# A two-layer cross-attention and expert kernel: first weights in two halves on two DMA queues, matmuls of zeros, another split of the expert work over the engines, and a new order

## The edit

- The first weights (`wk`, `wq` of layer 0) are loaded in two halves of columns. ScalarE's queue now issues x, the constants, the first columns of `wq` and the query table; SyncE's queue issues the rest.
- The selection matrices are built by ScalarE instead of VectorE; ScalarE also takes the absolute values of the feed-forward weights, where GpSimd multiplied by the sign.
- The repeats of MAX matmuls (WM) are gone. WD is a matmul of a zero 128x128 bf16 tile with 512 columns into a PSUM region that is free at that place; 48 of them stand in ORDER, twelve between the output rows of attention 1 (OP.1.1) and the transposes ahead of the experts (T.3), nine after the last D1.
- Experts: relu, square and high part on ScalarE, the low part (HL) on VectorE, the gates on GpSimd (with a power of -1 for the reciprocal). VectorE waits for the gates at the third unit.
- ORDER is new throughout; its end is shown.

```
-    "UP.9 LD.units4 PV.1.3.2 PV.1.3.3 OF.1.0 E.1.2 WM.18 E.1.3 op.1.0 OF.1.1 op.1.1 OP.1.0 WM.23 WM.12 OP.1.1 WM.13 N.3 T.3 "
-    "U1.0 RT U1.1 WM.11 U1.2 D1.0 GATE U1.3 D1.1 WM.19 U1.4 U1.5 D1.2 WM.14 D1.3 U1.6 D1.4 WM.3 U1.7 D1.5 QP.1.1 U1.8 D1.6 U1.9 "
-    "D1.7 D1.8 D1.9 "
...
+    "SC.1.3.2 PV.1.2.2 PV.1.2.3 OF.1.0 SC.1.3.3 PV.1.3.0 PV.1.3.1 PV.1.3.2 PV.1.3.3 QP.1.1 E.1.2 E.1.3 op.1.0 OF.1.1 op.1.1 "
+    "OP.1.0 UP.9 OP.1.1 WD.2 WD.38 WD.5 N.3 WD.45 WD.9 WD.3 WD.12 KP.1.1 WD.22 WD.25 WD.46 WD.40 WD.11 T.3 U1.0 U1.1 HL.0 HL.1 "
+    "U1.2 HL.2 U1.3 D1.0 RT GATE D1.1 U1.4 HL.3 D1.2 HL.4 U1.5 D1.3 U1.6 HL.5 HL.6 D1.4 D1.5 U1.7 HL.7 U1.8 D1.6 U1.9 HL.8 D1.7 "
+    "HL.9 D1.8 D1.9 WD.33 WD.17 WD.13 WD.26 WD.18 WD.44 LD.units4 WD.31 WD.23 WD.41 "
 )
...
+        elif kind == "WD":
+            region = min(until, key=until.get)
+            uses[e] = (region, count.get(region, 0))
...
+        def first_columns(eng, w):
+
+            eng.dma_start(w_att[:, W[w], :, 0:P], d[f"l0_w{w}"][:, 0:P].rearrange("(k p) n -> p k n", p=P)).then_inc(w_first[w], 16)
...
-            weight(0, "k")
+            first_columns(sp, "k")
             load(ctx_t[:, :, :], d["ctxT"].rearrange("(k p) n -> p k n", p=P), ctx_in)
-            load(x[:, :, :], d["x"].rearrange("(t p) n -> p t n", p=P), x_in)
-            load(consts[:, :], d["consts"], cols_in)
             load(tab_k[:, :, :], d["tab_k"], tabk_in)
-            weight(0, "q")
-            load(tab_q[:, :, :], d["tab_q"], tabq_in)
             load(mask8[:, :], d["mask8"], mask_in)
+            other_columns("k")
             weight(0, "v")
+            other_columns("q")
             load(rows[:, :, :], d["rows"].partition_broadcast(P), rows_in)
             for name in LOADS[:STAGES]:
...
-                for _ in range(repeats[key]):
-                    mm = pe.matmul(o, q_op[half, g, t * P:(t + 1) * P], k_op[half, key_group(l, g), :], start=True, stop=True)
-                filled(mm, key)
...
-                        pe.wait_ge(h1_last_ok, 1)
+                        pe.wait_ge(h1_ok, UNITS)
...
-                    pe.matmul(ps[:, 6, :], junk[:, 0, 0:P], junk[:, 0, :], start=True, stop=True)
+                    pe.matmul(ps[:, 6, :], idle[:, :], idle[:, :].unsqueeze(1).to_broadcast([P, S // P, P]), start=True, stop=True)
...
+                if kind == "WD":
+
+                    pe.matmul(before(e), idle[:, :], idle[:, :].unsqueeze(1).to_broadcast([P, S // P, P]), start=True, stop=True)
+                elif kind == "kp":
...
+            act.dma_start(x[:, :, :], d["x"].rearrange("(t p) n -> p t n", p=P)).then_inc(x_in, 16)
+            act.dma_start(consts[:, :], d["consts"]).then_inc(cols_in, 16)
+            first_columns(act, "q")
+            act.dma_start(tab_q[:, :, :], d["tab_q"]).then_inc(tabq_in, 16)
...
+            def selections():
+
+                act.wait_ge(sel_zero, 1)
+                s = sel[:, :, :, :].rearrange("p s i (a k d) -> p s i a k d", a=2, k=4)
+                src = ident[:, :].rearrange("p (i a d) -> p i a d", a=2, i=IN_BATCH)
+                for which, blocks in ((KHI, (0, 1)), (KLO, (2,)), (QHI, (0, 2)), (QLO, (1,))):
+                    for k in blocks:
+                        ins = act.copy(s[:, which, :, :, k, :], src)
+                ins.then_inc(sel_ok, 1)
+                act.copy(ident_b[:, :], ident[:, :]).then_inc(ident_b_ok, 1)
+
...
+                    act.wait_ge(signs_ok, j + 1)
+                    act.activation(buf[:, :], buf[:, :], ACT.Abs).then_inc(abs_ok, 1)
...
                     wait_full(act, e)
-                    if n >= 2:
-
-                        act.wait_ge(sq_ok, n - 1)
-                    elif n == 0:
+                    if n == 0:
 
                         act.wait_ge(pv_done, 2 * BATCHES * KT)
                     drained(act.activation(raw1[:, n % 2, :, :], view(e)[:, 0, :].rearrange("p (f n) -> p f n", f=UT), ACT.Relu), e)
+                    wait_free(act, e)
+                    if n >= 2:
+
+                        act.wait_ge(h1_ok, n - 1)
+                    act.activation(sq1[:, n % 2, :, :], raw1[:, n % 2, :, :], ACT.Square).then_inc(sq_ok, 1)
...
+                elif kind == "HL":
                     n = a[0]
-                    wait_free(dve, e)
-                    if n >= 2:
-
-                        dve.wait_ge(h1_ok, n - 1)
-                    if n == UNITS - 1:
-                        dve.wait_ge(sq_ok, n)
-                    dve.tensor_tensor(sq1[:, n % 2, :, :], raw1[:, n % 2, :, :], raw1[:, n % 2, :, :], ALU.mult).then_inc(sq_ok, 1)
+                    dve.wait_ge(h1_hi_ok, n + 1)
+                    dve.tensor_tensor(hid1[:, 1, n % 2, :, :], sq1[:, n % 2, :, :], hid1[:, 0, n % 2, :, :].bitcast(F32), ALU.subtract).then_inc(h1_ok, 1)
                 elif kind == "D1":
                     n = a[0]
                     if n < UNITS - 1:
                         wait_full(dve, e)
...
+                    if n == SHARED:
+                        dve.wait_ge(gate_done, 1)
...
-                    if n == UNITS - 3:
-
-                        dve.wait_ge(h1_hi_ok, UNITS)
-                        u = UNITS - 1
-                        dve.tensor_tensor(hid1[:, 1, u % 2, :, :], sq1[:, u % 2, :, :], hid1[:, 0, u % 2, :, :].bitcast(F32), ALU.subtract).then_inc(h1_last_ok, 1)
...
-                elif kind == "U1":
-                    n = a[0]
-                    if n == UNITS - 1:
-
-                        continue
-                    pool.wait_ge(h1_hi_ok, n + 1)
-                    pool.tensor_tensor(hid1[:, 1, n % 2, :, :], sq1[:, n % 2, :, :], hid1[:, 0, n % 2, :, :].bitcast(F32), ALU.subtract).then_inc(h1_ok, 1)
...
+                elif kind == "GATE":
+
+                    pool.wait_ge(exp_ok, 1)
+                    pool.wait_ge(top_ok, 1)
+                    link(pool.tensor_scalar(g_w[:, :, 2:3], g_w[:, :, 1:2], 1.0, 1.0, ALU.add, ALU.mult))
+                    link(pool.tensor_tensor(g_w[:, :, 2:3], g_w[:, :, 2:3], minus[:, :, :], ALU.pow))
+                    link(pool.tensor_scalar(g_w[:, :, 2:3], g_w[:, :, 2:3], tanhg[:, 3:4], 1.0, ALU.mult, ALU.mult))
+                    link(pool.tensor_tensor(g_w[:, :, 3:4], g_w[:, :, 1:2], g_w[:, :, 2:3], ALU.mult))
+                    for t in range(QT):
+                        for j in range(2):
+                            ins = pool.tensor_scalar(hot[:, t, j, :], cols[:, C_IOTA:C_IOTA + EXPERTS], top_f[:, t, j:j + 1], g_w[:, t, 2 + j:3 + j], ALU.is_equal, ALU.mult)
+                    link(ins)
+                    pool.tensor_tensor(gate[:, :, SHARED:UNITS], hot[:, :, 0, :], hot[:, :, 1, :], ALU.add).then_inc(gate_done, 1)
...
-                    pool.wait_ge(signs_ok, j + 1)
-                    link(pool.tensor_tensor(buf[:, :], buf[:, :], (w1_s, w2_s)[j][:, :, :].bitcast(F32).rearrange("p k n -> p (k n)"), ALU.mult))
+                    pool.wait_ge(abs_ok, j + 1)
```

More of the change, by code:

```diff
@@ L110, in plan_all @@
     return [tuple(int(v) if v.isdigit() else v for v in step.split(".")) for step in ORDER.split()]
[L113 to L121, removed]
 def key_group(l, g):
@@ L156, in regions_of @@
                 keys = [(*e, t) for t in range(QT)]
+            elif kind == "D0":
+                keys = [("D0", t) for t in range(QT) if e[1] == 0]
             for key in keys:
@@ L160, in regions_of @@
                 until[region] = place[emptied_by(key)]
+                if kind == "v":
+                    until[region] = max(until[region], place[(*e[:3], KT // 2 - 1)])
         elif kind == "PV" and e[3] == 0:
             use(("O", e[1], e[2]), "G")
+        elif kind == "WD":
+            region = min(until, key=until.get)
+            uses[e] = (region, count.get(region, 0))
     return uses
@@ L231, in bass_flamingo @@
         junk = sb("junk", [P, 2, S], BF16)
+        idle = sb("idle", [P, P], BF16)
         max_q = sb("max_q", [P, 2, HEADS * QT])
@@ L249, in bass_flamingo @@
         g_w = sb("g_w", [P, QT, 4])
-        hot = sb("hot", [P, 2, EXPERTS])
+        hot = sb("hot", [P, QT, 2, EXPERTS])
+        minus = sb("minus", [P, QT, 1])
         gate = sb("gate", [P, QT, UNITS])
@@ L262, in bass_flamingo @@
         plan = plan_all()
-        uses, repeats = regions_of(plan), repeats_of(plan)
+        uses = regions_of(plan)
         def wait_full(eng, key):
@@ L289, in bass_flamingo @@
         w_in = {w: sem(f"w{w}_in") for w in "kqvo"}
+        w_first = {w: sem(f"w{w}_first") for w in "kq"}
         W = {w: j for j, w in enumerate("kqvo")}
@@ L305, in bass_flamingo @@
         pv_done = sem("pv_done")
-        signs_ok, sizes_ok, masks_ok = sem("signs_ok"), sem("sizes_ok"), sem("masks_ok")
+        signs_ok, abs_ok, sizes_ok, masks_ok = sem("signs_ok"), sem("abs_ok"), sem("sizes_ok"), sem("masks_ok")
         thi_ok, tlo_ok = sem("thi_ok"), sem("tlo_ok")
@@ L311, in bass_flamingo @@
         unit_ok, unit_hi_ok = sem("unit_ok"), sem("unit_hi_ok")
-        h1_last_ok = sem("h1_last_ok")
```

(61 more changed lines are left out.)

## The program it belongs to

```
x  [4, 512, 256] f32, ctx [4, 512, 256] f32, 16 heads of 16, softmax over 512 keys
x = x + tanh(g_xattn[0]) * attention0(layernorm(x), ctx)     # rotary q and k, key mask, token mask
x = x + tanh(g_ffn[0])   * ffn0(layernorm(x))                # 256 -> 1024 -> 256, weights alpha * sign(w), gelu
x = x + tanh(g_xattn[1]) * attention1(layernorm(x), ctx)     # pair mask [512, 512]
x = x + tanh(g_ffn[1])   * experts(layernorm(x))

def experts(x):                                              # 8 experts, top 2, and one shared
    logits = x @ w_router.T
    weight, idx = top_k(softmax(logits), 2); weight /= sum(weight)
    moe    = sum over the 2 chosen e: weight_e * (square(relu(x @ w1[e].T)) @ w2[e].T)   # 256 -> 256 -> 256
    shared = square(relu(x @ ws1.T)) @ ws2.T                 # 256 -> 512 -> 256
    return shared + moe
```

## The kernel as it stood

| | before |
|---|---|
| median of 3 executions | 185.37 us (184.0 to 186.32) |
| profiled execution: its own time, span of its slowest core | 183.45 us, 181.7 us |
| spans of the 8 cores in it | 176.6 to 181.7 us |
| mean granted TensorE clock of the 8 cores | 0.943 to 0.981 |
| busy in the span: TensorE, VectorE, ScalarE, GpSimd | 160.4, 106.2, 86.0, 84.9 us |

### Its profile

One profiled execution on the slowest core, in us unless ns is written; L12 is line 12 of the kernel. 1 busy time (PEld: TensorE's weight loads), 2 busy tenths in 40 slices (PEclk: granted clock), 3 DMA queues, 4 the chain that ended last, 5 costly groups with the idle time before them and its releaser, 6 DMA issues.

```text
span 181.7 us, 2998 instructions; the slowest of 8 cores (176.6 to 181.7 us)
## 1 busy us (share of the span) xinstructions
PE 160.4 (88%) x1046; PEld 105.8 (58%) x1046; DVE 106.2 (58%) x285; ACT 86.0 (47%) x128; POOL 84.9 (47%) x63
## 2 busy tenths in 40 slices
PE   7619997989989999898898899999999499989993
PEld 2116834646545455797465554443436399989992
DVE  1173599864768213857728767864114443978784
ACT  2020464487764972494355247457762324234440
POOL 5013019899999992611599470000068103425530
PEclk9995899999999999999999999999999656999999
DMA  6899800180615080620000000000610000000001
GB/s 141 250 232 255 294 4 3 48 300 4 231 16 220 14 282 0 178 112 5 0 0 0 0 2 4 2 2 5 185 49 0 0 4 0 0 2 4 0 0 58
DMA packets 8926, 13.19 MB, mean 73 GB/s; under 512 B 720, under 2 KB 5200, under 8 KB 8912
## 3 DMA queue, kind: packets, MB, share of 16 engines
q1 hardware_dynamic: 8912, 13.00, 23.7%
HBM read 12.68 MB, written 0.26 MB: 71 GB/s over the span
## 4 chain that ended last, share of the span: by engine, by line
PE 66%; DVE 10%; issue 9%; DMA 6%; ACT 4%; POOL 2%; SPq 1%; DVEq 0%; POOLq 0%; ACTq 0%
PE ps L492 9%; PE ps L533 9%; PE ps L606 7%; PE ps L517 6%; DMA w_att<-in_l_wq 6%; PE ps L616 5%; PE ps L511 5%; PE ps L475 4%; PE ps L452 2%; DVE junk L1032 2%; PE ps L541 2%; PE ps L453 2%; PE ps L427 2%; PE ps L414 2%; PE ps L437 2%
## 5 line engine op out<-in xcount | busy, mean ns | idle before, releaser
L492 PE MATMUL ps<-k_op,q_op 64*128 64x512 f32 x75 | 23.4, 448 | 1.8 <-ACT q_op L789 0.9
L1032 DVE CUSTOM_DVE_ANT_0 junk<-ps,m_key 128x512 bf16<-128x512 f32 x32 | 20.7, 687 | 6.3 <-PE ps L492 6.1
L1032 DVE CUSTOM_DVE_ANT_0 junk<-ps,m_add_q 128x512 bf16<-128x512 f32 x32 | 20.4, 686 | 5.7 <-PE ps L492 5.4
L1252 POOL TENSOR_TENSOR hid<-sq,hid 128x512 fp32r<-128x512 f32 x9 | 11.6, 1290 | 21.7 <-ACT hid L896 21.7
L824 ACT ACTIVATE probs<-ps,key_bias 128x1024 f32<-128x1024 f32 x16 | 17.4, 1111 | 6.8 <-PE ps L517 6.7
L824 ACT ACTIVATE probs<-ps 128x1024 f32<-128x1024 f32 x16 | 16.3, 1025 | 7.3 <-PE ps L517 7.3
L533 PE MATMUL ps<-probs,values 128*17 128x256 f32 x256 | 18.3, 383 | 0.0
L1195 POOL TENSOR_SCALAR units_late<-stage 128x1024 fp32r<-128x1024 f32 x6 | 6.3, 1044 | 25.5 <-DMA stage<-in_units 25.2
L492 PEld LDWEIGHTS ps<-k_op,q_op 64*128 64x128 f32 x75 | 10.9, 184 | 11.8 <-issue 4.9
L517 PE MATMUL ps<-q_op,k_op 64*128 64x256 f32 x128 | 17.0, 322 | 0.6 <-ACT probs L824 0.6
L517 PEld LDWEIGHTS ps<-q_op,k_op 64*128 64x128 f32 x128 | 10.7, 184 | 10.8 <-issue 8.9
(11 more groups left out here) (156 smaller groups left out, 337.3 us busy)
## 6 DMA issues: line engine op xcount, KB each, us to landing
stage<-in_units SPq DMA_DIRECT2D x5, 1024.0 KB, 6.2
stage<-in_w1T SPq DMA_DIRECT2D x1, 1024.0 KB, 12.6
stage<-in_w2T SPq DMA_DIRECT2D x1, 1024.0 KB, 14.7
w_att<-in_l_wk SPq DMA_DIRECT2D x2, 256.0 KB, 4.4
ctx_t<-in_ctxT SPq DMA_DIRECT2D x1, 512.0 KB, 5.7
rope_keys<-in_tab_k SPq DMA_DIRECT2D x1, 512.0 KB, 8.3
w_att<-in_l_wq SPq DMA_DIRECT2D x2, 256.0 KB, 7.8
w_att<-in_l_wv SPq DMA_DIRECT2D x2, 256.0 KB, 6.5
```

The source lines that it names most:

```text
L492: mm = pe.matmul(o, q_op[half, g, t * P:(t + 1) * P], k_op[half, key_group(l, g), :], start=True, stop=True)
L1032: drained(dve.tensor_tensor_reduce(junk[:, len(maxima) % 2, :], view(e), mask, 1.0, LOWEST, ALU.add, ALU.max, max_q[:, l, col:col + 1]), e)
L1252: pool.tensor_tensor(hid1[:, 1, n % 2, :, :], sq1[:, n % 2, :, :], hid1[:, 0, n % 2, :, :].bitcast(F32), ALU.subtract).then_inc(h1_ok, 1)
```

## Expected

TensorE, busy 88% of the span, was taken as the bound. Savings of 2, 3.5 and 1.5 us less 1 us gave 6 us off 185.4; with half a microsecond kept back, 179.9 us, range 176.5 to 185.0.

## Measured

The edit saved 3.2% of the run time.

| | before | after |
|---|---|---|
| median of 4 executions each | 185.59 us (184.0 to 186.32) | 177.25 us (176.81 to 177.87) |
| ratio of comparable executions | | 0.968, 95% interval 0.962 to 0.973 |
| profiled execution: own time, span of the slowest core | 183.45, 181.7 us | 177.87, 176.0 us |
| busy in the span: TensorE, VectorE, ScalarE, GpSimd | 160.4, 106.2, 86.0, 84.9 us | 166.1, 95.9, 96.7, 67.0 us |

The kernel is 3.2% faster.

What follows compares the result with a forecast made beforehand.

Steps and rivals of the forecast that it cites:

- The split: Expert pipeline: squares to ScalarE, low part to VectorE, gates off VectorE, so D1 no longer waits for GpSimd; 1.5 us saved.
- The clock at the experts: Gap of the last layernorm ahead of the experts: twelve zero matmuls keep the clock up; about 3.5 us back on slow cores.
- The start: First query matmuls: first wq columns on a second queue end the wait, zeros in gaps keep the clock up; 2 us saved.
- One microsecond given back: Longer early ScalarE work (selections, absolute values) and zeros that hold real matmuls up were estimated to cost 1 us.
- the strongest counter-argument: New order and 48 zeros stall TensorE in attention or ahead of the experts, clock still falls: 189 us; chance of slower 0.07.

## Looking back

### Why the sum came out, and which of its terms did not

**The main cause.** The time fell by 3.2%, about 6 us (177.25 us after), and some 4.3 of them are made in the expert stage: with the new split of the expert work and twelve matmuls of zeros ahead of it, and nothing else of the change, the kernel before took 179.3 us instead of 183.6 (ratio 0.977, interval 0.974 to 0.980). From the first up matmul to the last addition to x all cores then took 30.1 to 30.2 us, as in the changed kernel, where they had taken 33.3 to 34.9. Two things made that stage long before: TensorE once waited 0.6 to 1.5 us for GpSimd's part of a unit, and its clock was low at the start of the stage. Now it neither waits nor loses its clock there.

**The split, put at 1.5 us, is worth about 2.** The prediction gave 1.5 us to moving the squares to ScalarE, the low part to VectorE and the gates to GpSimd. Put alone into the kernel before, with the new order of the expert steps, this took 2.4 us off (181.1 us, one execution). The stage fell by 1.5 to 2.1 us between cores of equal clock (33.3 to at most 31.8 at 0.88, 34.4 to 32.3 at 0.76), and a core that by chance ran the old split at full clock (in the kernel before without its repeats) took 32.0 us, 1.9 over the new one, so this part of the gain is not the clock's. The prediction saw that D1, the matmuls down, waited for GpSimd and did not see why for so long. Core 7 of the kernel before, VectorE and GpSimd in order of time (start, duration), and TensorE's wait that came of it:

```profile
147.79 1.26 DVE L1118 CAST top_f<-top_i 128x4 f32<-128x4 uint32 x1
...
150.90 1.39 DVE L1139 TENSOR_TENSOR sq<-raw 128x512 f32<-128x512 f32 x1 [1.19 <-ACT raw L892]
...
153.16 1.17 DVE L1123 TENSOR_SCALAR g_w<-g_w 128x2 f32<-128x2 f32 x1
```

```profile
147.72 1.30 POOL L1252 TENSOR_TENSOR hid<-sq,hid 128x512 fp32r<-128x512 f32 x1 [6.94 <-ACT hid L896]
150.45 1.29 POOL L1252 TENSOR_TENSOR hid<-sq,hid 128x512 fp32r<-128x512 f32 x1 [1.42 <-ACT hid L896]
153.02 1.29 POOL L1252 TENSOR_TENSOR hid<-sq,hid 128x512 fp32r<-128x512 f32 x1 [1.28 <-ACT hid L896]
```

```profile
159.31 1.66 PE L616 MATMUL ps<-units_early,hid 128*128 128x256 f32 x12 [1.51 <-POOL hid L1252]
```

A cast of four numbers took 1.26 us and ended at 149.05, when the GpSimd subtraction (147.72 + 1.30) ended; the small addition ended at 154.33, the subtraction beside it at 154.31. The square that began in the middle of one took 1.39 us, where squares outside took 0.68 to 0.69. It is the same on all eight cores: the cast takes 0.96 to 1.26 us and the addition 1.17 to 1.19, and both end 0.02 to 0.03 us behind the subtraction beside them. These held-up operations were on the chain: it ran through VectorE's router and gate steps to 156.5 us, then a square (0.70), ScalarE's rounding (0.63) and GpSimd's 1.27, and TensorE started again at 159.31 after waiting 1.5 us. Groups of VectorE in the experts on core 7 (busy us, mean ns of one), before:

```profile
L1139 DVE TENSOR_TENSOR sq<-raw 128x512 f32<-128x512 f32 x10 | 10.8, 1078 | 6.8 <-ACT raw L892 4.7 <-DVE x_tok L1147 2.0
```

and after:

```profile
L1141 DVE TENSOR_TENSOR hid<-sq,hid 128x512 fp32r<-128x512 f32 x10 | 6.9, 692 | 8.6 <-ACT hid L928 8.5
L1136 DVE CAST top_f<-top_i 128x4 f32<-128x4 uint32 x1 | 0.2, 170 | 0.0
```

VectorE's ten tensor-tensor operations (squares before, subtractions after) went from 1078 to 692 ns each and the cast from 1257 to 170 ns, with GpSimd's long subtractions gone from beside them. Cast, square and addition were longer by about 2.8 us together (an estimate from 1.26 against 0.17, 1.39 against 0.69, and 1.17 against some 0.2), more than the wait of 1.5 us. That the new split and order remove the wait is shown; that the overlap with GpSimd made it is argued from these rows, as no run removed the overlap alone. The Trainium skill says in "SBUF — State Buffer", section "SBUF: two separate sides", that VectorE (in a two-port mode, or with two SBUF inputs against a GpSimd operation that reads SBUF) and GpSimd share a port pair that one of them holds for a whole instruction while the other is blocked. The ends of the operations above, equal within 0.03 us, agree with it. One overlap in the changed kernel does not: GpSimd's power of -1 (two numbers in a row, 0.69 us by the profile) lies over VectorE's fourth subtraction for about 0.5 us on every core, and that subtraction takes 0.69 us like the others.

**The clock at the experts, put at 3.5 us, is worth 1 to 2.** This is the term that was too large. The prediction had zeros in the gap ahead of the experts keep the clock up, for 3.5 us on the slow cores. Without the twelve zeros the changed kernel took 178.2 us, 1.0 more (177.5 to 178.7 against 176.8 to 177.9); with the split on the kernel before, 179.3 us with them stand against 181.1 without, one execution. The mechanism was right: without them the granted clock from 138 to 146 us was 0.57 to 0.79 on seven of eight cores (a mix of its levels, 1.2 and 2.4 GHz), after TensorE had idled through the layernorm (2.7 us ahead of the transposes on core 3 there); with them it was 1.00 on all. The size was wrong for two reasons. With the new split the clock stays low for a shorter time: the two slowest cores of before had a clock of 0.63 between 140 and 154 us, while no core with the new split and no zeros fell below 0.76, and the stage of a typical core went only from 30.2 to 31.8 us, of the worst to 32.8. And the kernel's time is that of its slowest core. In the profiled execution of the changed kernel that is a core at 0.81 between 92 and 110 us, 2.8 us behind the others there, and the zeros ahead of the experts don't help it. The Trainium skill has, in "TensorE: Matmul & The Clock Gate", section "What's actually happening", two clock levels and the fall of the clock after idling. At the experts the granted clock agrees; the fall at 97 us on that core does not look like one after idling, for TensorE was busy for 4.85 of the 5 us ahead of it.

**The start, put at 2 us, brought nothing.** The prediction had the first query matmuls wait for the whole wq, and that wait go when its first columns come on a second queue, with zeros keeping the clock up. The first MAX matmul comes at 20.9 us in the median instead of 21.0. Three steps failed. The wait was smaller than it was read: of the 2.01 us ahead of the queries on the slowest core 0.6 were the copy of the transposed input, and only three of the eight cores of before waited for wq at all. The moved loads have a price: the transposes could begin earlier (at 9.9 us in the median; 11.1 with the loads put back), but the context lands later, and the first key matmul, which was at 7.0 us before, comes at 8.6 (7.3 with the loads put back). Why it lands later was not tested. And the clock was low somewhere in the first 24 us on six of eight cores, before and after. The new order, which sets a zero matmul and a pair of key matmuls between the transposes and the queries, did not eat a gain: with the old order and the new loads the first MAX matmul comes at 21.3 us. In the order that the changed kernel has, the loads do count: with those of before it took 179.0 us, 1.7 more.

**One microsecond given back; instead 1.7 came.** The prediction took 1 us off for longer early work on ScalarE and for zeros in the way. It left out of the sum that the repeats of MAX matmuls leave with the change. Attention 0 took 53.5 us before and 51.8 after. With the order of before but no repeats it took 51.7 us on the cores that kept their clock, in the changed kernel and in the kernel before alike, so the repeats had held the path and the new order is no quicker by itself. The changed kernel with that order took 178.3 us, 1.0 more, and four of its cores lost the clock in that stage, where none of the changed kernel did. Of the 1.3 us between feed-forward 0 and the last layernorm only 0.3 is left between cores that kept their clock throughout (63.0 to 62.7); the rest goes with the clock of the others.

So 6 us were forecast and 6 found, but by luck: a start that brought nothing and a clock term half as large or less were made up by the split, by the repeats that no term counted, and by a deduction of 1 us that was not needed. The measured 177.25 us still lies 2.7 us under the 179.9 forecast, for the sum was taken off the median of before, 185.4 us, where 177.25 us and the ratio of 0.968 give a comparable time of 183.1. The stalls in attention that the strongest counter-argument named did not come.

### What to carry to other kernels

Before moving work between engines, look for tiny operations that take a microsecond, and for what ends at the same moment on GpSimd: taking GpSimd off a critical stretch can be worth more than the duration of its own operation (here 1.9 us against 1.3). A filler matmul is worth its place in a gap after which the clock falls, and on a kernel of many cores only as far as the slowest core is one that falls there. Fillers inside a busy stretch can cost their time: ten repeats in attention 0 took 1.8 us. The thirteen zeros that the changed kernel has in the same stretch show no such cost (51.8 us against 51.7 with the old order and no fillers), though whether they are free or paid for by the new order was not tested. When one load is made earlier, look at what lands later for it. And compare a stage between cores of equal clock before its gain is given to one cause.

### What the runs showed of the hardware

The granted clock falls in places that differ from core to core of one execution of the same program: in the changed kernel two cores ran at 0.81 from 92 to 110 us and six at 1.00, with the same instructions, and on the slower of the two the clock fell while TensorE was busy (4.85 of the 5 us from 92 to 97 us). Of the eight cores of the variant without the twelve zeros, the one that had been at 0.81 there was also the only one that kept 1.00 at the experts. A kernel whose time is the maximum over eight cores pays for the unluckiest of them: the spans after are 170.7 to 176.0 us, and the core with a mean clock of 1.000 is the one at 170.7.
